# A graph-attention loop with its source rows, edge weights and block sums moved to other places

### What does this kernel compute?

```python
x = _layernorm(x + _L0_gnn_ref(x, edge_attr_128, fc_w, attn, edge_type_100, src, dst))   # first layer

# second layer, _L1_gnn_ref
h = features @ W.T + b
s1 = h @ a1_w + a1_b[0]
s2 = h @ a2_w + a2_b[0]
e = s1[src] + s2[dst]
e = where(e >= 0, e, 0.01 * e)
m = segment_max(e, src)                  # softmax over the edges of each source node
ex = exp(e - m[src])
denom = segment_sum(ex, src)
att = ex / denom[src]
out = segment_sum(att[:, None] * h[dst], src)

x = _layernorm(x + out)
```

### What does the change do?

In the second loop:

- The source numbers of the sorted edges are written once to device memory as bf16, and SyncE loads each group's 512 numbers to all 128 partitions (`loc_row`), four groups ahead; the four TensorE multiplications that spread them are gone, and `mT` is bf16.
- `s1` and the maximum are split into three bf16 parts each, so that the product with `mT` is a bf16 one of six columns; VectorE adds the parts up.
- ScalarE multiplies the gathered rows with the attention (`scale`); the one-hot is no longer weighted and is built for a whole group in one VectorE operation (`spread`).
- The sums stand in SBUF in `o_all`, one column range for each block, whose address VectorE reads in `update`; the stores, and the read at the end, are gone. GpSimd clears `o_all` first.
- The node blocks are 122 rows (52 blocks) everywhere in the second layer, and transfers of such blocks are split into partitions 0 to 111 and 112 to 121.
- `s1` of the blocks no longer passes through device memory, and the gathers no longer wait for it.

```diff
 # SyncE
-            def store(g, k, lead):
-                r = sp.value_load(blk_i[0:1, bass.ds(g, 1)], min_val=0, max_val=NS)
-                row = sp.snap(r * BN)
-                sp.wait_ge(st_ready, g + 1)
...
-                sp.dma_start(o_dram[bass.ds(row, BN), :], st[0:BN, k, :]).then_inc(st_out, 16)
+            def sources(g, k, lead):
+                if not lead:
+                    sp.wait_ge(mT_ready, g - RSLOTS + 1)
+                sp.dma_start(loc_row[:, k % RSLOTS, :],
+                             loc_dram[bass.ds(g, 1), :].to_broadcast([P, GE])).then_inc(loc_in[k % RSLOTS], 16)
...
-            for q in range(7):
-                sp.dma_start(o_sb[:, 7 * q:7 * q + 7, :],
-                             o_dram[0:NP, :].rearrange("(b p) k -> p b k", p=P)[:, 7 * q:7 * q + 7, :]).then_inc(o_in[q], 16)
 # GpSimd
-            pool.wait_ge(h_out, 16 * 7)
+            pool.memset(o_all, 0.0).then_inc(o_zero, 1)
+            pool.wait_ge(h_out, 32 * len(CHUNKS))
 
             def group1(g, k, lead):
-                pool.wait_ge(i1_ready, 3 * g + 3)
+                pool.wait_ge(i1_ready, g + 1)
 # ScalarE
-            act.wait_ge(l1_ready, 1)
+            act.wait_ge(s_dec, 1)
...
+            def scale(g, k, lead):
+
+                act.wait_ge(pr_ready, g + 1)
+                for u in range(TG):
+                    nc.scalar.activation(hg[k][:, u, 0:P + 1], hg[k][:, u, 0:P + 1], ACT.Identity, bias=0.0,
+                                         scale=pr[:, k % 2, u:u + 1]).then_inc(h_scaled, 1)
+
-            def step1(g, k, lead):
-                penalty(g, k, lead)
+            def step1(g, k, lead, last=False):
+                if not last:
+                    penalty(g + 1, (k + 1) % S1, lead and k < S1 - 1)
                 if not (lead and k == 0):
                     probs(g - 1, (k - 1) % S1, lead)
-                decays(g, k, lead)
+                    scale(g - 1, (k - 1) % S1, lead)
+                    decays(g - 1, (k - 1) % S1, lead)
 # TensorE
-                for u in range(TG):
-                    pe.matmul(WP[k % 2][:, u * P:(u + 1) * P], srcb[:, k, u:u + 1].to_broadcast([P, P]), ident_b[:, :],
-                              start=True, stop=True)
...
                 for u in range(TG):
-                    mm = pe.matmul(EPS_T[:, 2 * u:2 * u + 2], mT[:, k % 2, u * P:(u + 1) * P], smn[:, k % 2, :],
-                                   start=True, stop=True)
+                    mm = pe.matmul(EPS_T[:, u * 2 * PARTS3:(u + 1) * 2 * PARTS3], mT[:, k % 2, u * P:(u + 1) * P],
+                                   mparts[:, k, :, :].rearrange("p c a -> p (c a)"), start=True, stop=True)
...
-                    mm = pe.matmul(AP_[:, 0:P + 1], pw[:, k % 2, u, :], hg[k][:, u, 0:P + 1],
+                    mm = pe.matmul(AP_[:, 0:P + 1], spots[k % 4][:, u, :], hg[k][:, u, 0:P + 1],
 # VectorE
-                v.tensor_scalar(mT[:, k % 2, :], WP[k % 2][:, :], iota_col[:, 0:1], None,
+                v.tensor_scalar(mT[:, k % 2, :], loc_row[:, k % RSLOTS, :], iota_col[:, 0:1], None,
                                 ALU.is_equal).then_inc(mT_ready, 1)
 
             def update(g, k, lead):
 
+                r = dve.value_load(blk_i[0:1, bass.ds(g, 1)], min_val=0, max_val=NS * OROW)
...
-                v.scalar_tensor_tensor(st[:, now, 0:P + 1], st[:, (k - 1) % SLOTS, 0:P + 1], decay[:, now:now + 1],
-                                       AP_[:, 0:P + 1], ALU.mult, ALU.add).then_inc(st_ready, 1)
+                v.scalar_tensor_tensor(o_all[:, bass.ds(r, OROW)], o_all[:, bass.ds(r, OROW)], decay[:, now:now + 1],
+                                       AP_[:, 0:OROW], ALU.mult, ALU.add).then_inc(st_ready, 1)
...
-                ins = v.tensor_scalar(pw[:, k % 2, u, :], iota_row[:, :], srcf[:, k, u:u + 1],
-                                      pr[:, k % 2, u:u + 1], ALU.is_equal, ALU.mult)
...
+            def spread(g, k, lead):
+
+                if k >= 4 or not lead:
+                    dve.wait_ge(o_done, g - 3)
+                v.tensor_tensor(spots[k % 4], iota_row[:, :].rearrange("p (o w) -> p o w", o=1).to_broadcast([P, TG, P]),
+                                ssf[:, bass.ds(g * TG, TG)].rearrange("p (u o) -> p u o", o=1)
+                                .to_broadcast([P, TG, P]), ALU.is_equal).then_inc(spots_ready, 1)
+
+            def step1(g, k, lead, last=False):
                 prev = None if lead and k == 0 else (g - 1, (k - 1) % S1, lead)
-                members(g, k, lead)
                 if not (lead and k < LAG):
                     update(g - LAG, (k - LAG) % S1, lead)
+                max_old(g, k, lead)
+                maximum(g, k, lead)
+                if prev:
+                    edge_parts(*prev)
+                max_raw(g, k, lead)
                 if prev:
                     edge_sum(*prev)
+                max_lrelu(g, k, lead)
+                if prev:
                     edge_lrelu(*prev)
+                max_rest(g, k, lead)
+                if prev:
                     edge_shift(*prev)
...
+                max_out(g, k, lead)
+                if not last:
+                    members(g + 1, (k + 1) % S1, lead and k < S1 - 1)
+                spread(g, k, lead)
```

More of the change, by code:

```diff
@@ L17 @@
 E = 100000
-NB = -(-N // P)
-NP = NB * P
-NLAST = N - (NB - 1) * P
+NP = P * -(-N // P)
 BN = 122
@@ L23 @@
 NS = -(-N // BN)
+NX = NS * BN
+NLAST = N - (NS - 1) * BN
+PARTS = ((0, 112), (112, BN))
+CHUNKS = [(q, min(q + 8, NS)) for q in range(0, NS, 8)]
 TG = 4
@@ L45 @@
 J = 32
+PARTS3 = 3
+RSLOTS = 4
 RLAG = 3
@@ L129, in build @@
         onehot = arena[:, :].bitcast(BF16).rearrange("p (b t) -> p b t", b=NS)
[L130 to L140, removed]
+        h_end, o_end = NS * HX, NS * HX + (NS + 1) * OROW
+        h_sb = arena[0:BN, 0:h_end].rearrange("p (b k) -> p b k", b=NS)
+        o_all = arena[:, h_end:o_end]
+        o_sb = arena[0:BN, h_end:o_end].rearrange("p (b k) -> p b k", b=NS + 1)
+        xn = arena[0:BN, o_end:o_end + NS * P].rearrange("p (b k) -> p b k", b=NS)
+        accT = sb("accT", [P, max(NP + W, NX)])
+        stats = sb("stats", [BN, NS, 6])
+        mv = sb("mv", [BN, NS, 2])
+        rstd = sb("rstd", [BN, NS])
+        nmr = sb("nmr", [BN, NS])
+        s1t = sb("s1t", [NS, P])
         xT = sb("xT", [P, 2, P])
@@ L160, in build @@
         idx1 = sb("idx1", [P, S1, TG], I32)
-        srcb = sb("srcb", [P, S1, TG], BF16)
-        srcf = sb("srcf", [P, S1, TG])
         vmax = sb("vmax", [P, 1])
[L164 to L168, removed]
+        mparts = sb("mparts", [P, S1, 2, PARTS3], BF16)
+        rest = sb("rest", [P, 1])
+        sm = sb("sm", [P, TG, 2])
+        top = sb("top", [P, 2])
+        top_old = sb("top_old", [P, 2])
+        dm = sb("dm", [P, 4])
         decay = sb("decay", [P, 4])
-        el = sb("el", [P, 3, TG])
+        el = sb("el", [P, 2, TG])
         ed = sb("ed", [P, 2, TG])
         pr = sb("pr", [P, 2, TG])
-        st = sb("st", [P, SLOTS, OROW])
         ss = rank_pay[:, :, :].rearrange("p a k -> p (a k)")[:, 0:CH * P].bitcast(I32)
@@ L185, in build @@
         src_i, dst_i = [w_flat[:, j * T0:(j + 1) * T0].bitcast(I32) for j in range(2)]
-        mT, pen = [w_flat[:, 2 * j * GE:2 * (j + 1) * GE].rearrange("p (s k) -> p s k", s=2) for j in range(2)]
+        mT = w_flat[:, 0:GE].bitcast(BF16).rearrange("p (s k) -> p s k", s=2)
+        pen = w_flat[:, 2 * GE:4 * GE].rearrange("p (s k) -> p s k", s=2)
         row_room = [e_sb[:, :, :, :].rearrange("p s u k -> p (s u k)")[:, j * TG * HROW:(j + 1) * TG * HROW]
@@ L192, in build @@
         y_flat = y[:, 0, :, :].rearrange("p a k -> p (a k)")
+        y_high = y[:, 1, :, :].rearrange("p a k -> p (a k)")
         y_all = y[:, :, :, :].rearrange("p a u k -> p (a u) k")
+        loc_i = y_high[:, 0:CH * P].bitcast(I32)
+        loc_b = hs[:, :, :].rearrange("p a k -> p (a k)")[:, GE:GE + CH * P // 2].bitcast(BF16)
+        loc_row = z[:, 1, :, :].rearrange("p a k -> p (a k)").bitcast(BF16).rearrange("p (s k) -> p s k", s=RSLOTS)
         at_f, at_r = z_flat[0:NREL, 0:D4], z_flat[0:NREL, D4:2 * D4]
         pos = [y_flat[:, 0:T0], z_flat[:, 0:T0]]
-        pw = z_flat.rearrange("p (s u k) -> p s u k", s=2, u=TG)
+        hs_flat = hs[:, :, :].rearrange("p a k -> p (a k)")
+        spots = [f.rearrange("p (u k) -> p u k", u=TG)
+                 for f in (z_flat[:, 0:GE], z_flat[:, GE:2 * GE], w_flat[:, GE:2 * GE], hs_flat[:, GE:2 * GE])]
         junk = hs[:, :, :].rearrange("p a k -> p (a k)")[:, 0:GE]
         sd = y_flat[:, 0:CH * P].bitcast(I32)
+        ssf = y_high[:, 0:CH * P]
+        s1_rest = accT[:, 0:G1]
         both = z_flat[:, 0:CH * P].bitcast(I32)
@@ L202, in build @@
         ge = msg_flat[0:NS, 2 * G1:3 * G1]
+        s1_parts = msg_flat[:, TG * HROW:TG * HROW + 2 * G1].bitcast(BF16)[:, 0:G1 * PARTS3].rearrange(
+            "p (g c) -> p g c", c=PARTS3)
         before = accT[0:NS, 2 * GE:2 * GE + T0]
@@ L216, in build @@
         s_load = sem("s_load")
```

(206 more changed lines are left out.)

116 lines of the change are left out of this document (47 added, 69 removed).

### What does the profiler show before the change?

How to read it: one execution, slowest core, us unless ns; L and a number is a source line. 1 busy time by engine, 2 the same in 40 slices (tenths; PEclk the granted TensorE clock), 3 DMA queues, 4 the chain that set the end, 5 groups by cost and what they waited for, 6 DMA issues and landing times.

```text
span 2822.3 us, 58661 instructions
## 1 busy us (share of the span) xinstructions
PE 2498.8 (89%) x13407; PEld 1680.7 (60%) x13407; DVE 2478.1 (88%) x6370; ACT 1348.5 (48%) x3882; POOL 1987.3 (70%) x1818
## 2 busy tenths in 40 slices
PE   5799999999999999999999956888888888888881
PEld 2255555555555555555555545878787877888781
DVE  7799999999999999999999975777777777777776
ACT  0166666666666666666666622232323232322222
POOL 0288778887888788778877706777777777777770
PEclk8899999999999999999999967787778787777775
DMA  1133333333333333333333232333333233333433
GB/s 46 49 95 95 98 99 94 95 98 99 94 95 98 99 94 95 98 99 94 95 98 99 67 94 63 66 66 66 65 66 66 65 66 65 66 66 66 65 66 96
DMA packets 164124, 230.44 MB, mean 82 GB/s; under 512 B 36621, under 2 KB 92454, under 8 KB 164092
## 3 DMA queue, kind: packets, MB, share of 16 engines
q0 software_dynamic: 57984, 108.19, 17.9%
q1 hardware_dynamic: 106107, 121.89, 15.1%
HBM read 207.99 MB, written 21.94 MB: 81 GB/s over the span
## 4 chain that ended last, share of the span: by engine, by line
PE 70%; DVE 9%; POOL 9%; issue 8%; DMA 2%; SPq 1%; DVEq 1%; ACT 1%; POOLq 0%; ACTq 0%
PE FP L709 26%; PE WP L718 18%; PE AP L728 6%; PE AP L828 5%; PE FP L809 5%; POOL xg L504 4%; PE EP L819 4%; PE EP L739 3%; POOL e_sb L504 3%; POOL msg L504 2%; PE WP L806 1%; DMA xg<-h_rows,idx 1%; DVE y L971 1%; PE FP L788 1%; DVE z L1235 1%
## 5 line engine op out<-in xcount | busy, mean ns | idle before, releaser
L466 POOL DMA_INDIRECT xg<-in_x,pks x784 | 1013.2, 1292 | 360.9 <-issue 185.6
L709 PE MATMUL FP<-fc_sb,e_sb 128*128 128x512 f32 x1568 | 835.5, 614 | 13.2 <-DMA e_sb<-in_e 13.2
L545 ACT ACTIVATE w_sb<-WP 128x512 f32<-128x512 f32 x784 | 467.2, 596 | 468.3 <-PE WP L718 389.7
L718 PE MATMUL WP<-at_p,rel_oh 100*128 100x512 bf16 x2352 | 638.0, 379 | 1.7 <-ACT rel_oh L537 1.7
L718 PEld LDWEIGHTS WP<-at_p,rel_oh 100*128 100x128 bf16 x2352 | 228.5, 97 | 547.1 <-issue 449.2
L504 POOL DMA_INDIRECT xg<-h_rows,idx x416 | 394.1, 947 | 207.8 <-issue 120.7
L1023 DVE TENSOR_TENSOR z<-FP,w_sb 128x1024 f32<-128x1024 f32 x392 | 479.4, 1223 | 20.3 <-ACT w_sb L545 13.4
L1030 DVE SCALAR_TENSOR_TENSOR y<-z 128x2048 f32<-128x2048 f32 x196 | 448.0, 2286 | 0.0
L504 POOL DMA_INDIRECT e_sb<-h_rows,idx x312 | 296.0, 949 | 95.1 <-issue 92.3
L1160 DVE TENSOR_SCALAR w_sb<-WP,iota_col 128x512 f32<-128x512 f32 x208 | 155.8, 749 | 193.0 <-PE FP L809 189.6
L709 PEld LDWEIGHTS FP<-fc_sb,e_sb 128*128 128x128 f32 x1568 | 268.3, 191 | 78.9 <-DMA e_sb<-in_e 13.3
(11 more groups left out here) (203 smaller groups left out, 3602.3 us busy)
## 6 DMA issues: line engine op xcount, KB each, us to landing
e_sb<-in_e SPq DMA_DIRECT2D x196, 256.0 KB
rel_sb<-in_rel_g SPq DMA_DIRECT2D x196, 200.0 KB
out_blocks<-st SPq DMA_DIRECT2D x208, 61.5 KB
xg<-in_x,pks POOLq DMA_INDIRECT x784
xg<-h_rows,idx POOLq DMA_INDIRECT x416
e_sb<-h_rows,idx POOLq DMA_INDIRECT x312
h_rows<-arena SPq DMA_DIRECT2D x7, 455.0 KB, 4.2
arena<-out_blocks SPq DMA_DIRECT2D x7, 451.5 KB, 6.7
```

The source lines that it names most:

```text
L466: pool.indirect_dma_start(xg[:, k, u, 0:P], None, x[:, :], bass.IndirectOffsetOnAxis(ap=pks[:, k, u:u + 1], axis=0)).then_inc(xg_in[k], 16)
L545: nc.scalar.activation(w_sb[:, u // 2, u % 2, :], WP[u % 2][:, :], ACT.Copy).then_inc(w_copied, 1)
L709: mm = pe.matmul(FP[u // 2][:, u % 2, :], e_sb[:, k, u, :], fc_sb[:, :], start=True, stop=True)
L718: mm = pe.matmul(WP[u % 2][:, :], rel_oh[:, k % 2, u * P:(u + 1) * P], at_p[:, j, :], start=(j == 0), stop=(j == 2))
```

### How fast was the old version?

| What | Value |
|---|---|
| time, median of 3 runs | 2822.36 us (2820.96 to 2823.63) |
| the profiled execution: its time, its span | 2824.3 us, 2822.3 us |
| busy share of the span: PE, PEld, DVE, ACT, POOL | 89%, 60%, 88%, 48%, 70% |
| granted TensorE clock, mean | 0.886 |
| chain of waits, shares: PE, DVE, POOL, issue | 70%, 9%, 9%, 8% |
| second loop, 2100 to 2300 us: busy PE, DVE, ACT, POOL | 167.8, 151.4, 60.2, 151.5 us |

### Faster or slower?

The kernel now needs 0.76% more time.

The kernel became slower by 0.7%: 2842.94 us (2839.15 to 2846.73) against 2822.12 us, ratio 1.0076, 95% interval 1.0065 to 1.0087.

A forecast was written before the change was run, and what follows sets the result against it. GpSimd's gather calls were taken to bound the second loop; 2822 us less 13 at its ends plus 30 of gathers held by the new one-hot made 2839, lowered to 2834 us, range 2803 to 2870.

The forecast's parts named there:

- The pace: Second loop: GpSimd's 832 gather calls, 1.25 us each, set the time; the loop cannot get shorter than about 1041 us.
- The main cause: Second loop: the new two-SBUF-input one-hot holds gathers in about half the groups, 0.3 us each, 30 us in all.
- The ends: Before and after the second loop's gathers: shorter start, last updates, first division and closing normalisation, together -13 us.
- The sums in SBUF: Second loop's end: sums already in SBUF remove the 7.1 us between the last update and the first division.
- From the landing of the last gather to the last update: Second loop's end: penalty made ahead and shorter steps cut 16 us to an estimated 10, a gain of 6.
- The start: Before the first gather: no wait for s1's round trip saves about 7 us; three more node blocks and new decoding take 4.
- The closing normalisation: After the second loop: it handles 52 blocks for 49, costing about 2.5 us more.
- The shading: Total time: the phase may spare some calls from holds, so the 2839 us sum was lowered to 2834.
- The way to faster: Second loop: one-hot falls between two gather starts in most groups, holds vanish, about 2809 us; faster overall given 0.36.
- The fear that the address load in VectorE's update pushes its step over 5.0 us: Second loop: the address load makes VectorE's step exceed 5.0 us, and the kernel then passes 2860 us.

### Why was the prediction right?

The forecast was slower, by a sum of 2839 us shaded to 2834, and the kernel took 2842.9.

**The pace.** The claim was that GpSimd's 832 gather calls set the second loop, at 1.25 us a call, and that work taken off TensorE and VectorE saves nothing there. A gather call takes 0.94 us and starts 0.30 us after the end of the one before; what a call takes beyond 0.94 is called held. With the row of column numbers that the new one-hot reads moved to PSUM, which removes the hold, the loop took 1038.3 us from first to last gather, against 1041.1 before the change (which the forecast took for the shortest possible), although TensorE's busy time from 2100 to 2500 us had gone from 331.7 to 278.9 us and VectorE's from 305.9 to 264.8. The 2.8 us of difference are the calls' own: they were busy 788.9 us before and 786.0 in that run, because the old one-hots had held some of them. With one more VectorE operation of 0.68 us a group, its row in PSUM too, the loop still took 1038.0 us.

**The main cause: the new one-hot holds the gathers.** It is one VectorE operation of 512 elements a group with both inputs in SBUF. The forecast was that it catches about half of the groups for 0.3 us each, 30 us in all. Measured: 98 of the 208 one-hots stretched a gather, 47%, by 0.33 us each, 32.2 us in all, and all calls were busy 29.5 us longer than before the change. This is what made the kernel slower: 29.5 us more in the loop against 11.2 us gained at its ends is the 18.3 us between the two traced executions. With the same operation's row of column numbers in PSUM the kernel took 2808.9 us instead of 2842.9; with a spare operation of two SBUF inputs added to that, whose result nobody reads, 2828.9; with the spare one's row in PSUM as well, 2810.9. So the price of this operation belongs to its second SBUF input, not to VectorE's extra work, the source rows or ScalarE's new pass. That 30 was forecast and 29.5 came out is partly luck: all calls of the changed kernel were held for 34.8 us, and the forecast left out that the four old one-hots, which went, had already cost 5.1. The page "SBUF — State Buffer" of the Trainium skill, section "Who interferes with whom", says that a VectorE instruction with two SBUF inputs contends with a GpSimd instruction that reads SBUF, and one with at most one such input, outside the two-port modes, does not; the two forms of the one-hot agree, with 34 us between them. A gather reads its row numbers from SBUF, which would make it such an instruction; no run here took that read away. Operations of 128 elements with one SBUF input held calls too, though briefly (4.4 us in all where the one-hot was built by four of them); no run shows in which mode they ran.

**The ends.** Forecast -13 us (the terms add up to -13.6), measured -11.2; the misses partly cancelled. The sums in SBUF gave the full 7.1. From the landing of the last gather to the last update a gain of 6 was forecast (16 to 10); it went to 13.2, a gain of 2.8, for which one wait can be seen: the last group's product of `mT` was ready at about 2785.4, and VectorE, which takes the updates of older groups first, read it at 2789.1 only. The start was to gain 3 and gained 1.1 in these two traces: GpSimd no longer waits for `s1`, but for the rows of `h`, the last of which are sent off at 1700.2; the gathers start at 1705.0, although the first row numbers were ready by 1703. The five traces that share the new start have their first gather at 1705.0 to 1707.8, so a gain at the start is not shown. The closing normalisation cost 0.8 instead of 2.5.

**The shading.** The sum was taken down by 5 us because the timing of one-hot and calls might spare some calls. In the changed kernel it spared hardly any: 47% of the one-hots stretched a call, against the 48% of the forecast's own sum (0.6 us of each 1.25). With the spare operation of two SBUF inputs it was 32%, so it can.

**The way to faster.** It was said that without holds the kernel takes about 2809 us, if the one-hot fell between two gather starts; with the row in PSUM it took 2808.9, by another way. That the numbers meet is partly luck: the ends gave about 2 us less than forecast, and the holds of the old one-hots, which the forecast did not count, went as well and gave about 3. The fear that the address load in VectorE's update pushes its step over 5.0 us did not come true: that load is in all these kernels, and with the row in PSUM the loop took 1038.3 us for 208 groups, 4.99 us a group.

### What carries over to other kernels?

Before work is taken off an engine, look whether its stage is paced by another: here the two engines with the largest busy shares had slack, and an engine at 70% hardly ever waited for another. Where GpSimd issues indirect gathers back to back, look for long VectorE operations beside them that read two inputs from SBUF: take one input from PSUM, where a copy of a constant will do (no holds were left in the one-hot), or use several short operations with a scalar for each partition (holds of at most 0.12 us). The merged operation that was shorter for VectorE cost 28 us more than the four. Check what is new on the other engines against the start times of the pacing one: how many of its calls begin inside the new operation, and how much longer those are.

### What did the runs show of the hardware?

- It matters what VectorE runs when a gather starts: in the changed kernel 295 calls began while VectorE ran nothing, and all of them together were held for 0.3 us. The one at 2199.57 took 0.95 us although a one-hot began at 2199.97, during it.
- A held call is released about 0.12 us before the recorded end of the operation (0.11 to 0.13 in all 98 held calls of the changed kernel's one-hot). A call that begins 0.03 us into it loses 0.53 us, one that begins in its last 0.15 us loses nothing.
- VectorE operations with a single SBUF input and a scalar for each partition hold gathers as well, and release them at the same point before their end; they cost little because they are short. Of the calls that began inside a one-hot of 128 f32 elements (0.28 to 0.34 us), about a third were stretched, by 0.07 us each (53 of 171 before, 56 of 168 with the four operations). The bf16 operation of 512 elements that builds `mT` (0.35 us) stretched 11 of 32 in the changed kernel, by 0.10 us each. Beside operations with an input in PSUM no such stretch was seen (0 of 107 for the 512 elements of the old `mT`, 0 of 158 for the one-hot with its row in PSUM).
- The hold also goes the other way: of the 170 operations that built `mT` in the changed kernel while a gather ran, 55 took over 0.40 us, up to 0.59, instead of 0.35. VectorE had the time, so this did not show in the result.
- The granted TensorE clock in the loop, a mixture of 1.2 and 2.4 GHz, fell from 0.79 to 0.65 of full speed (2100 to 2500 us) as TensorE's busy time fell from 331.7 to 281.7 us. It cost no time that can be seen here: with the one-hot's row in PSUM the clock was 0.69 and the loop shorter than before.
